# The tail of a Fourier layer: four passes over the image against one pipeline of 32 slots

## The chip, the cores and the metric

The kernel runs on one core of a Trainium2 chip. The metric is the device time of one execution in microseconds, here the median of three runs. A profiled execution of the same program gives the trace. In it a core has five engines that run their own instruction queues in order: TensorE (PE; PEld is its weight loads), VectorE (DVE), ScalarE (ACT), GpSimd (POOL) and SyncE (SP), which only issues transfers here. They wait for each other by semaphores.

## What is computed

Four layers on x of 2 x 128 x 128 x 64: row attention, a Fourier neural operator, and two triangle multiplications. The change lies in the second layer, the operator, behind its attention. The layer takes x1 as 256 images of 128 x 64 (two batches of 128); p is the attention's projected result and xn the normed x1. The tail is two spectral convolutions with norms:

```python
a   = inorm(p + xn)              # p + xn lies in m.Y; a = a1 * Y + b1
y   = inorm(a)                   # a2 * Y + b2
h   = gelu(inorm(spectral_conv(y, m0)) + m0_skip * y)
z   = inorm(spectral_conv(h, m1)) + m1_skip * h
out = x1 + a + inorm(z) * mon_w + mon_b
```

`inorm` takes mean and variance over each image; `spectral_conv` is a forward real FFT, a product with a table of 32 x 33 modes, and an inverse FFT. In the kernel each FFT is a chain of small matmuls with constant cosine and sine tables.

## The kernel before

The data live in two tiles of 128 partitions (batch and channel column) by 16384, `m.X` and `m.Y`. Work goes in 32 chunks of 512 columns (`CH`), four images of 128 columns each (`ROWS`). `fourier_operator` runs its stages one after the other, each in a block of its own that ends in a barrier of all engines. Behind `project_back` these are:

1. `image_moments`, `inverse_root` and some 128x128 column operations (L1778 to L1799): the scales of the first norms.
2. `convolve(..., first=True)`. Per chunk: ScalarE scales the images (`prepare`, L1585, recorded at the helper's L1458); TensorE does the **columns** (L1537), ScalarE copies them out (L1576), TensorE does the **modes** (L1545), VectorE multiplies with the table (`scale_modes`, L1506), TensorE does the inverse **rows** (L1367, L1368 in `inverse_rows`), ScalarE copies them out (L1601), TensorE does the **outputs** (L1556), VectorE copies them to `m.X` (L1512) and takes the statistics of each image (L1451). The loop runs the columns and modes of one chunk beside the rows and outputs of the chunk before; two sets of buffers alternate.
3. `norm_columns`: statistics of all 256 images to scale and shift, on VectorE, TensorE and ScalarE (a square root and a reciprocal).
4. `convolve(..., first=False)`: the same loop with normed images (`normed`), the skip term (`prepare`, L1498) and a gelu (L1593) ahead of the columns. SyncE stores the gelu's result to DRAM (`chunks_kept`).
5. `norm_columns`, then `second_skip`: SyncE loads the gelu's result again, ScalarE norms (L1458), VectorE adds (L1677) and takes statistics (L1451).
6. `norm_columns`, then `second_residual`: SyncE loads x1 (`x_kept`), ScalarE norms, GpSimd adds the two (L1712), VectorE adds to `m.Y` (L1723) and takes the statistics for the next layer (L1728).

Behind it `layer` lets GpSimd clear the layer's semaphores, and `group_norm_columns` aggregates (L305). The order on each engine is written out by hand; semaphores carry the dependences.

Of the kernel before, what the change touches and what calls it, by code (L numbers as in the profile page):

```python
# [22 lines left out]
F32 = mybir.dt.float32  # L23
F32R = mybir.dt.float32r
ALU = mybir.AluOpType
ACT = mybir.ActivationFunctionType
AX_X = mybir.AxisListType.X
ds = bass.ds

P = 128  # L30
# [32 lines left out]
def shape_constants():  # L63
# [29 lines left out]
    c["iw"] = iw.reshape(P, P)  # L93
    s0 = np.sqrt(2048.0)
# [1359 lines left out]
def scaled_images(act, tile, scale, shift, c, out):  # L1454

    chunk, scale, shift = tile[:, ds(c * CH, CH)], scale[:, ds(c * ROWS, ROWS)], shift[:, ds(c * ROWS, ROWS)]
    for r in range(ROWS):
        ins = act.activation(out[:, r, :], chunk[:, r * N:(r + 1) * N], ACT.Identity, scale=scale[:, r:r + 1], bias=shift[:, r:r + 1])  # L1458
    return ins


def convolve(nc, m, t, s, table, first):


    a = Arena(t.q_region, t.work.shape[1])
    stage, pre = a.take(2, ROWS, N), a.take(4, ROWS, N)
    u_sb = a.take(2, ROWS, 2 * B * NU)
    scaled = a.take(2, ROWS, B * NS)
    z_sb = a.take(2, CH)
    k = m.consts  # L1470

    def bank_u(par, half):
        return m.ps[2 * par + half][:, 0:2 * 2 * B * NU].rearrange("p (r u) -> p r u", r=2)

    def run(eng, step):

        step(0, 0)
        with eng.Fori(0, NCH // 4 - 2) as c4:
            for four in range(4):
                step(4 * c4 + 1 + four, (1 + four) % 4)  # L1480
        for c in range(NCH - 7, NCH):
            step(c, c % 4)

    def within(c, ahead):

        return not isinstance(c, int) or 0 <= c + ahead < NCH

    with nc.Block() as block:
        @block.vector
        def _(dve):  # L1490
            dve.sem_inc(s.cv_out, 2)
            dve.sem_inc(s.cv_done, 2)

            def prepare(c, four):
                dve.wait_ge(s.cv_part, c + 1)
                chunk, scale = m.Y[:, ds(c * CH, CH)], t.a2s[:, ds(c * ROWS, ROWS)]
                for r in range(ROWS):
                    last = dve.scalar_tensor_tensor(out=pre[:, four, r, :], in0=chunk[:, r * N:(r + 1) * N], scalar=scale[:, r:r + 1],  # L1498
                                                    in1=pre[:, four, r, :], op0=ALU.mult, op1=ALU.add)
                last.then_inc(s.cv_pre, 1)  # L1500

            def scale_modes(c, par):
                dve.wait_ge(s.cv_modes, c + 1)
                if not isinstance(c, int) or c >= 2:
                    dve.wait_ge(s.cv_z, c - 1)
                dve.tensor_tensor(scaled[:, par].rearrange("p r (s b) -> p r s b", b=B),  # L1506
                                  m.ps[4 + par][:, 0:ROWS * B * NS].rearrange("p (r s b) -> p r s b", r=ROWS, b=B),
                                  table.unsqueeze(1).unsqueeze(3).to_broadcast([P, ROWS, NS, B]), ALU.mult).then_inc(s.cv_scaled, 1)

            def finish(c, par):  # L1510
                dve.wait_ge(s.cv_out, c + 3)
                dve.tensor_copy(m.X[:, ds(c * CH, CH)], m.ps[6 + par][:, :]).then_inc(s.cv_done, 1)  # L1512
                dve.wait_ge(s.cv_done, c + 3)
                moments_of_rows(dve, m, m.X, c)

            def step(c, four):
                par = four % 2
                if not first and within(c, 3):
                    prepare(c + 3, (four + 3) % 4)
                if within(c, -1):  # L1520
                    finish(c - 1, 1 - par)
                if within(c, 1):
                    scale_modes(c + 1, 1 - par)

            for c in range(0 if first else 3):
                prepare(c, c)
            scale_modes(0, 0)
            run(dve, step)
            finish(NCH - 1, 1)

        @block.tensor
        def _(pe):
            def columns_to_modes(c, four):
                par = four % 2
                pe.wait_ge(s.cv_stage, c + 1)
                for r in range(ROWS):
                    mm = pe.matmul(bank_u(par, r // 2)[:, r % 2, :], (pre[:, four] if first else stage[:, par])[:, r, :], k["fw"][:, :],  # L1537
                                   start=True, stop=True)
                mm.then_inc(s.cv_u, 1)

            def modes(c, par):
                pe.wait_ge(s.cv_u_sb, 2 * c + 2)
                u = u_sb[:, par].rearrange("p r (i s b) -> p i r s b", i=2, b=B)
                for i, part in enumerate("ri"):
                    mm = pe.matmul(m.ps[4 + par][:, 0:ROWS * B * NS], k["fin_" + part][:, :], u[:, i, :, 0:NS, :],  # L1545
                                   start=(i == 0), stop=(i == 1))
                mm.then_inc(s.cv_modes, 1)
# [10 lines left out]
            def step(c, four):  # L1558
                par = four % 2
                if within(c, 1):  # L1560
                    columns_to_modes(c + 1, (four + 1) % 4)
# [874 lines left out]
```

## Time and profile before

| | us |
|---|---|
| median of three runs | 2366.71 (2366.04 to 2371.59) |
| profiled execution | 2368.85, its span 2366.8 |
| granted TensorE clock, mean | 0.909 of 2.4 GHz |
| busy over the whole span | PE 1873, DVE 1653, ACT 1583, POOL 480 |

The span is from the first to the last instruction; the profiled execution's own time is 2 us longer. Busy times of engines overlap. TensorE's clock is granted at two levels, 1.2 and 2.4 GHz; 0.50 and 1.00 in the tables.

### The profile page before, as it was taken

What the parts mean: (1) busy time and instruction counts of PE and PEld (TensorE: products, weight loads), DVE (VectorE), ACT (ScalarE), POOL (GpSimd) and SP (SyncE); (2) the same over time, 40 slices, a digit from 0 to 9 for tenths busy, and PEclk for the clock granted to TensorE, in tenths of its full rate; (3) what the DMA queues carried; (4) which work ended last, traced back from release to release, by engine and by line L of the source; (5) the groups of instructions that cost most, each with busy time, mean ns of one, the idle gap of its engine ahead of it and who ended that gap; (6) DMA issues with size and microseconds to landing.
All of it is one profiled execution on the core that took longest, in us unless ns stands there. A gap on an engine that the chain in (4) does not pass through costs nothing. (4 is left out here: it accounts for less than half of the span.)

```text
span 2366.8 us, 51522 instructions
## 1 busy us (share of the span) xinstructions
PE 1873.1 (79%) x14228; PEld 1407.5 (59%) x14228; DVE 1652.5 (70%) x4160; ACT 1582.7 (67%) x3907; POOL 480.1 (20%) x494
## 2 busy tenths in 40 slices
PE   3999638799988999999889698000878887689898
PEld 2666427688867999998467476000356632246643
DVE  5777777799957888886445477776668388357446
ACT  2777413388888888887767586853766564576776
POOL 1555231000000000001500000033257421136411
PEclk9999869799999999999989799555999999799999
DMA  4000100200000000000000011432312134222057
GB/s 161 1 0 0 55 0 0 116 27 0 0 0 1 1 0 0 0 0 1 0 1 0 19 71 54 138 94 58 120 71 84 44 124 124 89 87 89 27 182 243
DMA packets 65008, 123.36 MB, mean 52 GB/s; under 512 B 10672, under 2 KB 13744, under 8 KB 63280
## 3 DMA queue, kind: packets, MB, share of 16 engines
q1 hardware_dynamic: 60624, 121.51, 14.8%
q10 hardware_dynamic: 4320, 1.09, 0.2%
q8 instruction: 29, 0.48, 0.1%
q14 instruction: 35, 0.29, 0.0%
HBM read 63.85 MB, written 58.72 MB: 52 GB/s over the span
## 5 line engine op out<-in xcount | busy, mean ns | idle before, releaser
L1345 PE MATMUL bank<-l_pt,X 128*128 128x128 f32 x2176 | 266.0, 276 | 0.0
L1279 DVE SCALAR_TENSOR_TENSOR X<-X 128x256 f32<-128x256 f32 x544 | 227.1, 479 | 46.1 <-ACT X L1308 46.0
L1345 PEld LDWEIGHTS bank<-l_pt,X 128*128 128x128 f32 x2176 | 254.7, 193 | 0.0
L1308 ACT ACTIVATE X<-X 128x256 f32 (+1 forms) x544 | 231.9, 500 | 3.3 <-PEq L1160 3.3
L1387 POOL TENSOR_TENSOR Y<-Y,X 128x512 f32 x32 | 40.0, 1268 | 767.4 <-ACT X L1422 767.4
L1458 ACT ACTIVATE l_q<-X,l_pt 128x128 f32 (+1 forms) x384 | 157.1, 482 | 32.4 <-POOL l_q L1712 20.4
L1086 PE MATMUL bank<-X,l_q 128*128 128x128 f32 x1280 | 157.0, 279 | 9.6 <-DVE l_q L1040 9.6
L1086 PEld LDWEIGHTS bank<-X,l_q 128*128 128x128 f32 x1280 | 150.7, 195 | 10.8 <-DVE l_q L1040 9.9
L2091 PE MATMUL bank<-l_ws_parts,l_pj_high 64*128 64x256 f32 x1024 | 126.9, 307 | 29.8 <-POOL l_pj_low L2076 13.2
L1334 PE MATMUL bank<-c_eye,X 128*128 128x128 f32 x1088 | 142.9, 275 | 5.6 <-DVE X L1279 5.6
L314 PE MATMUL bank<-col,c_avg 128*128 128x2 f32 x8 | 2.3, 363 | 169.5 <-DVE col L307 169.5
L1040 DVE SCALAR_TENSOR_TENSOR l_q<-X,l_q 128x256 f32<-128x256 f32 x320 | 132.2, 479 | 4.4 <-ACT l_q L1115 3.9
L1115 ACT ACTIVATE l_q<-X 128x256 f32<-128x256 f32 x320 | 133.6, 493 | 0.0
L2091 PEld LDWEIGHTS bank<-l_ws_parts,l_pj_high 64*128 64x128 f32 x1024 | 89.4, 188 | 66.6 <-DVE Y L2112 28.2
L1334 PEld LDWEIGHTS bank<-c_eye,X 128*128 128x128 f32 x1088 | 123.2, 142 | 5.8 <-DVE X L1279 5.8
L1712 POOL TENSOR_TENSOR l_q<-l_q 128x512 f32<-128x512 f32 x32 | 40.5, 1266 | 416.1 <-DMA l_q<-x_kept 383.4
L2138 ACT ACTIVATE l_pj_sig<-bank 128x256 f32<-128x256 f32 x256 | 84.5, 382 | 60.0 <-PE bank L2091 59.6
L1317 ACT COPY X<-bank 128x512 f32<-128x512 f32 x136 | 79.7, 586 | 60.8 <-PE bank L1334 60.2
L574 ACT ACTIVATE l_probs<-bank,l_neg 128x128 f32<-128x128 f32 x256 | 90.7, 367 | 32.7 <-DVE l_neg L608 32.7
L2030 DVE SCALAR_TENSOR_TENSOR Y<-bank,l_shift,l_nz_rs 128x512 f32 (+1 forms) x64 | 58.8, 926 | 70.8 <-ACT l_nz_rs L2016 70.8
L1537 PEld LDWEIGHTS bank<-c_fw,l_q 128*128 128x128 f32 x512 | 72.3, 199 | 57.1 <-issue 21.5
L314 PEld LDWEIGHTS bank<-col,c_avg 128*128 128x128 f32 x8 | 2.0, 310 | 172.6 <-DVE col L307 172.6
(306 smaller groups left out, 5135.8 us busy)
## 6 DMA issues: line engine op xcount, KB each, us to landing
chunks_kept<-l_nz_x SPq DMA_DIRECT2D x64, 256.0 KB, 2.0
gates_kept<-l_pj_g SPq DMA_DIRECT2D x64, 256.0 KB, 2.0
l_ot_x<-chunks_kept SPq DMA_DIRECT2D x64, 256.0 KB, 3.4
l_ot_g<-gates_kept SPq DMA_DIRECT2D x64, 256.0 KB, 3.8
X<-in_x SPq DMA_DIRECT2D x4, 2048.0 KB, 14.3
x_kept<-Y SPq DMA_DIRECT2D x8, 1024.0 KB, 10.7
chunks_kept<-l_q SPq DMA_DIRECT2D x32, 256.0 KB, 2.0
l_q<-chunks_kept SPq DMA_DIRECT2D x32, 256.0 KB, 2.7
```

What stands on the lines that cost most here:

```text
L574: e = act.activation(probs[:, par, h, r, :], scored[h][:, r * N:(r + 1) * N], ACT.Exp, scale=scale, bias=neg[:, j:j + 1], accum_out=total[ ...
L1040: last = dve.scalar_tensor_tensor(out=left[:, three, a, :], in0=t.xs_flat[:, Q0 + 2 * a + 1, :], scalar=t.g[:, 2 * a + 1, ds(n, 1)], in1=l ...
L1086: mm = pe.matmul(m.ps[b][:, 0:N], left[:, three, a, b * N:(b + 1) * N], t.xd[:, a, b, :], start=(a == 0), stop=(a == tiles - 1))
L1115: ins = act.activation(left[:, three, a, :], t.xs_flat[:, Q0 + 2 * a, :], ACT.Identity, scale=t.g[:, 2 * a, ds(n, 1)])
L1279: last = dve.scalar_tensor_tensor(out=values[:, g % 2, n, :], in0=t.xs_flat[:, ds(2 * p + 1, 1), :].rearrange("p a n -> p (a n)"), scalar= ...
L1308: ins = act.activation(values[:, g % 2, n, :], t.xs_flat[:, ds(2 * p, 1), :].rearrange("p a n -> p (a n)"), ACT.Identity, scale=t.v[:, ds( ...
L1317: act.copy(v_sb[:, g % 2, 0, :], m.ps[2 * (g % 2)][:, :]).then_inc(s.av_sb0, 1)
L1334: mm = pe.transpose(m.ps[2 * (g % 2) + b][:, n * P:(n + 1) * P], values[:, g % 2, n, b * N:(b + 1) * N], m.consts["eye"][:, :])
L1345: mm = pe.matmul(m.ps[4 + 2 * par + b][:, 0:N], v_sb[:, g % 2, b, n * P:(n + 1) * P], t.pt[:, b, 4 * g + n, :], start=(g == 0 and n == 0), ...
L1458: ins = act.activation(out[:, r, :], chunk[:, r * N:(r + 1) * N], ACT.Identity, scale=scale[:, r:r + 1], bias=shift[:, r:r + 1])
L2091: mm = pe.matmul(m.ps[2 * h + b][:, r * 4 * C:(r + 1) * 4 * C], part[b * C:(b + 1) * C, four, token:token + N], ws_parts[b * C:(b + 1) * C ...
L2138: last = act.activation(sig[:, h, b].rearrange("p r q n -> p r (q n)"), halves[h][b][:, :, 2:4, :].rearrange("p r q n -> p r (q n)"), ACT. ...
```

## The change

Stages 2 to 6 become one function, `transforms`, with one block of 32 slots and a tail of six more, all written out (no hardware loops).

- **Two transforms in each slot.** `item(slot, lane)` says which: slots 0 to 3 do two chunks of the first convolution, slots 4 to 27 one of the first (lane 0, chunk slot + 4) and one of the second (lane 1, chunk slot - 4), slots 28 to 31 two of the second.
- **No scaling ahead of the first convolution:** it reads `m.Y` as it is, and the scale goes into the later coefficients. ScalarE, not VectorE, copies the outputs to `m.X` (`take_pixels`), and VectorE takes their statistics from PSUM (`pixels`).
- **Other matmul shapes.** Columns: for each image and batch a half of the partitions as weights, 68 moving columns. Rows: 16 matmuls with 32 columns of weights, each into 32 partitions. Outputs: four matmuls of 64 by 64 with 256 moving columns.
- **Coefficients in groups of four chunks.** Thirteen events (slots 2, 4, 8, ..., 28, 30, 32 to 35). An event covers up to three kinds at once (first norm, second norm, last norm): VectorE prepares (`squares`), TensorE averages (`averages`), VectorE reads (`take_averages`), GpSimd makes variances, VectorE makes a first guess of the inverse root (`seed`), and GpSimd refines it by three Newton steps and makes the coefficients. Each GpSimd step waits for the one before by a semaphore.
- **Later work hung onto slots.** `prepare` (p1 * Y + X) from slot 3; gelu from slot 3, which applies scale and shift itself; the skip term (`skip_term`) from slot 10, `weigh` (al * X + bt into one of four buffers `w`) from slot 13, `finish` from slot 16. Gelu's results stay in twelve SBUF buffers `g`; they no longer go through DRAM.
- **x1 is added by DMA:** after `weigh`, GpSimd issues a transfer that accumulates x1 into `w` (`residual`), and `finish` waits for it.

In the setup one column operation (`a2s`) gives way to three (`a2q`, `sb`, `cb`); two small constant tables are loaded more at the start; the layer has 69 semaphores to clear where it had 80.

The core of the diff (removed functions are in the listing above):

```diff
+SLOTS, TAIL = NCH, 6
...
+def prepared_in(slot):
+    if slot < 27:
+        return (slot - 3,) if slot >= 3 else ()
+    return (2 * slot - 30, 2 * slot - 29) if slot < 31 else ()
+
+def weighed_in(slot):
+    if slot < 34:
+        return (slot - 13,) if slot >= 13 else ()
+    return {34: (21, 22), 35: (23, 24, 25, 26), 36: (27, 28, 29, 30), 37: (31,)}[slot]
...
+            def columns(slot, lane):
+                n = 2 * slot + lane
+                convolution, c = item(slot, lane)
+                if convolution:
+                    pe.wait_ge(s.g, c + 1)
+                if n:
+                    pe.wait_ge(s.u_sb, 2 * n)
...
+                for r in range(ROWS):
+                    for b in range(B):
+                        half = slice(b * W, (b + 1) * W)
+                        mm = pe.matmul(u_banks[b][:, r * 2 * NU:(r + 1) * 2 * NU], source[half, r, :], k["fw_b"][half, :],
+                                       start=True, stop=True)
+                mm.then_inc(s.u, 1)
...
+            def rows(slot, lane):
+                n = 2 * slot + lane
+                pe.wait_ge(s.scaled, n + 1)
+                if n:
+                    pe.wait_ge(s.z_sb, n)
+                for b in range(B):
+                    for q in range(2):
+                        at = slice((2 * b + q) * H, (2 * b + q + 1) * H)
+                        for pair in range(2):
+                            for part in range(2):
+                                rows_of = slice((2 * pair + part) * 32, (2 * pair + part + 1) * 32)
+                                mm = pe.matmul(z_bank[rows_of, at], scaled[:, lane, b, 2 * pair + q, 1 - part:NS - part],
+                                               k["ih"][:, part * H:(part + 1) * H], start=True, stop=True)
+                mm.then_inc(s.z, 1)
...
+            columns(0, 0)
+            modes(0, 0)
+            for slot in range(SLOTS):
+                columns(slot, 1)
+                rows(slot, 0)
+                if slot in events:
+                    averages(slot)
+                modes(slot, 1)
+                outputs(slot, 0)
+                if slot + 1 < SLOTS:
+                    columns(slot + 1, 0)
+                rows(slot, 1)
+                if slot + 1 < SLOTS:
+                    modes(slot + 1, 0)
+                outputs(slot, 1)
...
+            take_columns(0, 0)
+            for slot in range(SLOTS):
+                take_columns(slot, 1)
+                take_rows(slot, 0)
+                if slot:
+                    take_pixels(slot - 1, 1)
+                for c in prepared_in(slot)[:-1]:
+                    gelu(c)
+                if slot + 1 < SLOTS:
+                    take_columns(slot + 1, 0)
+                take_rows(slot, 1)
+                for c in prepared_in(slot)[-1:]:
+                    gelu(c)
+                take_pixels(slot, 0)
+                for c in weighed_in(slot):
+                    weigh(c)
...
+            def residual(c):
+
+                pool.wait_ge(s.f_w, c + 1)
+                pool.dma_start(w[:, c % 4], m.x1[:, c * CH:(c + 1) * CH], accum_op=ALU.add).then_inc(m.sem_added[c % 4], 16)
...
+            for slot in range(SLOTS + TAIL):
+                if slot in events:
+                    variances(slot)
+                    inverse_roots(slot)
+                    coefficients(slot)
+                for c in weighed_in(slot):
+                    residual(c)
...
+            for slot in range(SLOTS):
+                if slot:
+                    pixels(slot - 1, 1)
+                if slot in events:
+                    squares(slot)
+                for c in prepared_in(slot)[:1]:
+                    prepare(c)
+                if slot in events:
+                    take_averages(slot)
+                scale_modes(slot, 1)
+                for c in prepared_in(slot)[1:]:
+                    prepare(c)
+                pixels(slot, 0)
+                if slot in events:
+                    seed(slot)
+                for which in added_in(slot)[:1]:
+                    add(which)
+                if slot + 1 < SLOTS:
+                    scale_modes(slot + 1, 0)
+                for which in added_in(slot)[1:]:
+                    add(which)
```

`added_in` gives two skip terms (slots 10, 11, 14, 15, 18, ...) or two finishes (slots 16, 17, 20, 21, ...) to a slot; the tail has four additions in each of its slots, first eight skip terms and four finishes mixed, then three times four finishes.

Three places in the programs, engine by engine. First ScalarE in the second convolution before (`l_q` holds copies and gelu results, `l_pt` the scales; one chunk is two column copies, a row copy, a gelu and four normed images):

```order
L1576 COPY l_q<-bank 128x272 x2
L1601 COPY l_q<-bank 128x512
L1593 ACTIVATE l_q<-l_q 128x512
L1458 ACTIVATE l_q<-X,l_pt 128x128 x4
L1576 COPY l_q<-bank 128x272 x2
```

and after, one full slot, from the row copy of lane 1 (L1665) over gelu (L1688), pixels (L1669) and weighing (L1678) to the next slot's column copies (L1661):

```order
L1665 COPY l_pt<-bank 128x512
L1688 ACTIVATE l_q<-l_pt 128x128 x4
L1669 COPY X<-bank 128x512
L1678 ACTIVATE l_pt<-X,l_pt 128x128 x4
L1661 COPY l_q<-bank 128x272 x2
L1665 COPY l_pt<-bank 128x512
L1669 COPY X<-bank 128x512
L1661 COPY l_q<-bank 128x272 x2
```

Between two column copies there now stand a row copy, eight activations of one image each and a pixel copy, or, in the other half of the slot, a row copy and a pixel copy alone.

Second, TensorE in a step before (modes, outputs, columns, and the first of the eight rows matmuls):

```order
L1545 MATMUL bank<-l_q,c_fin_i 128x264
L1556 MATMUL bank<-l_q,c_iw 128x512
L1537 MATMUL bank<-c_fw,l_q 128x136 x4
L1367 MATMUL bank<-c_ih,l_q 64x128
L1368 MATMUL bank<-c_ih,l_q 64x128
```

and after, in a slot with an event (rows L1607, averages L1630 and L1632, modes L1593, outputs L1617, columns L1582 of a chunk of the first convolution, read from Y):

```order
L1607 MATMUL bank<-c_ih,l_q 32x128 x16
L1630 MATMUL bank<-l_pt,c_avg 128x48 x2
L1632 MATMUL bank<-l_q,c_avg 128x48 x2
L1593 MATMUL bank<-l_q,c_fin_r 128x264
L1593 MATMUL bank<-l_q,c_fin_i 128x264
L1617 MATMUL bank<-l_pt,c_iw_b 64x256 x4
L1582 MATMUL bank<-c_fw_b,Y 128x68 x8
```

The order of the four kinds in a step stays; each is in more and smaller matmuls, and the averages come between rows and modes.

Third, GpSimd at the end of the program after (last Newton step and coefficients of event 35, then transfers that add x1; before, GpSimd had 32 additions L1712 there and no transfer):

```order
L1744 TENSOR_SCALAR l_q<-l_q 128x16
L1745 TENSOR_TENSOR l_q<-l_q 128x16
L1766 TENSOR_TENSOR l_pt<-l_pt,l_q 128x16
L1767 TENSOR_TENSOR l_q<-l_q,l_pt 128x16
L1768 TENSOR_TENSOR l_pt<-l_pt,l_q 128x16
L1720 DMA l_pt<-x_kept 128x512 x9
```

The last nine transfers, of chunks 23 to 31, stand behind the whole of event 35 in GpSimd's queue.

## Rows read from the trace of the kernel before

**Rows 1.** Stage table: us; busy PE, PEld, DVE, ACT, POOL; PEclk; DMA; GB/s.

```profile
1196.00:1325.00 129.00, 125.88 (x952) 95.70 (x952) 63.91 (x192) 85.08 (x213) 0.00 (x0) 0.98 0.00 1
...
1340.00:1474.00 134.00, 128.61 (x960) 98.03 (x960) 92.54 (x312) 102.33 (x246) 0.00 (x0) 0.96 0.17 63
...
1486.00:1545.00 59.00, 0.00 (x0) 0.00 (x0) 49.86 (x159) 51.51 (x126) 0.00 (x0) 0.50 0.48 140
...
1558.00:1635.00 77.00, 0.00 (x0) 0.00 (x0) 69.80 (x160) 49.84 (x122) 40.29 (x32) 0.50 0.36 101
```

**Rows 2.** Timeline, VectorE, end of setup: start, us, instruction, [idle before <- releaser].

```profile
1190.62 0.26 DVE L1799 TENSOR_SCALAR l_small<-l_small,c_row_sign 128x66 f32<-128x66 f32 x1
1198.85 0.43 DVE L1506 TENSOR_TENSOR l_q<-bank,l_small 128x264 f32<-128x264 f32 x1 [7.98 <-PE bank L1545]
```

**Rows 3.** Timeline, one step of the first convolution, all engines.

```profile
1262.83 0.32 PE L1367 MATMUL bank<-c_ih,l_q 128*64 128x128 f32 x1
...
1262.94 0.68 ACT L1576 COPY l_q<-bank 128x272 f32<-128x272 f32 x2 [0.73 <-PE bank L1537]
1262.98 0.87 DVE L1451 BATCH_NORM_STATS2 bst<-X  x4 [0.16 <-DVE X L1512]
...
1263.65 0.27 PE L1368 MATMUL bank<-c_ih,l_q 128*64 128x128 f32 x1
1263.86 0.71 PE L1545 MATMUL bank<-l_q,c_fin_r 128*128 128x264 f32 x2
1263.97 0.59 ACT L1601 COPY l_q<-bank 128x512 f32<-128x512 f32 x1 [0.36 <-PE bank L1368]
...
1264.46 1.65 ACT L1458 ACTIVATE l_q<-Y,l_pt 128x128 f32 x4
1264.85 1.02 PE L1556 MATMUL bank<-l_q,c_iw 128*128 128x512 f32 x2
1265.05 0.43 DVE L1506 TENSOR_TENSOR l_q<-bank,l_small 128x264 f32<-128x264 f32 x1 [1.20 <-PE bank L1545]
1265.71 1.09 PE L1537 MATMUL bank<-c_fw,l_q 128*128 128x136 f32 x8
...
1266.73 0.32 PE L1367 MATMUL bank<-c_ih,l_q 128*64 128x128 f32 x1
```

**Rows 4.** Timeline, VectorE, second convolution.

```profile
1385.24 1.14 DVE L1498 SCALAR_TENSOR_TENSOR l_q<-Y,l_pt,l_q 128x128 f32<-128x128 f32 x4 [0.80 <-ACT l_q L1458]
```

**Rows 5.** Timeline, VectorE, residual pass: first chunk, last chunk.

```profile
1559.28 1.96 DVE L1723 SCALAR_TENSOR_TENSOR Y<-Y,l_pt,l_q 128x128 f32 x4 [4.77 <-POOL l_q L1712]
...
1632.74 1.12 DVE L1723 SCALAR_TENSOR_TENSOR Y<-Y,l_pt,l_q 128x128 f32 x4
1634.04 0.69 DVE L1728 BATCH_NORM_STATS2 bst<-Y  x1 [0.18 <-DVE Y L1723]
```

**Rows 6.** Timeline, TensorE, row attention.

```profile
49.79 0.97 PEld L494 LDWEIGHTS bank<-l_k,l_q 64*128 64x128 f32 x16 [1.67 <-ACT l_probs L574]
...
52.40 1.06 PE L483 MATMUL bank<-l_wsv,l_rows 128*128 128x128 f32 x8
```

**Rows 7.** Groups of GpSimd: xcount | busy, mean ns | idle before.

```profile
L800 POOL TENSOR_TENSOR l_q<-l_q 128x96 f32<-128x96 f32 x4 | 1.8, 451 | 0.3
L800 POOL TENSOR_TENSOR X<-X 128x32 f32<-128x32 f32 x2 | 0.6, 306 | 0.2
```

**Rows 8.** DMA issues: KB each, median us to landing.

```profile
x_kept<-Y SPq DMA_DIRECT2D x8, 1024.0 KB, 10.7
chunks_kept<-l_q SPq DMA_DIRECT2D x32, 256.0 KB, 2.0
...
l_q<-x_kept SPq DMA_DIRECT2D x32, 256.0 KB, 2.7
```

**Rows 9.** Timeline, VectorE, behind the residual pass.

```profile
1641.25 1.02 DVE L305 BATCH_NORM_AGGREGATE col<-bst 128x2 f32<-128x192 f32 x1 [6.52 <-PEq L251]
```

**Rows 10.** Stage table, a piece of the first skip path.

```profile
700.00:720.00 20.00, 16.89 (x197) 12.35 (x198) 12.80 (x11) 20.00 (x29) 0.00 (x0) 1.00 0.00 0
```

More of the change, by code:

```diff
@@ L1451, in moments_of_rows @@
         dve.bn_stats(moments[:, r, :], chunk[:, r * N:(r + 1) * N])
[L1454 to L1486, printed above, removed]
-    with nc.Block() as block:
+SLOTS, TAIL = NCH, 6
@@ L1510, in finish @@
[L1510 to L1523, printed above, removed]
@@ L1525, in _ @@
-            for c in range(0 if first else 3):
-                prepare(c, c)
-            scale_modes(0, 0)
[L1528 to L1547, printed above, removed]
-            def rows(c, par):
-                pe.wait_ge(s.cv_scaled, c + 1)
-                inverse_rows(pe, m, par, scaled).then_inc(s.cv_z, 1)
-            def outputs(c, par):
-                pe.wait_ge(s.cv_z_sb, c + 1)
-                pe.wait_ge(s.cv_done, c + 1)
-                pe.matmul(m.ps[6 + par][:, :], k["iw"][:, :], z_sb[:, par], start=True, stop=True).then_inc(s.cv_out, 1)
[L1558 to L1561, printed above, removed]
-                rows(c, par)
-                if within(c, 1):
-                    modes(c + 1, 1 - par)
-                outputs(c, par)
-            columns_to_modes(0, 0)
-            modes(0, 0)
-            run(pe, step)
@@ new lines, in finish @@
+            def finish(c):
+                dve.wait_ge(m.sem_added[c % 4], 16 * (c // 4 + 1))
+                for r in range(ROWS):
+                    at = c * ROWS + r
+                    ins = dve.scalar_tensor_tensor(out=m.Y[:, at * N:(at + 1) * N], in0=m.Y[:, at * N:(at + 1) * N],
+                                                   scalar=t.a1[:, at:at + 1], in1=w[:, c % 4, r * N:(r + 1) * N],
+                                                   op0=ALU.mult, op1=ALU.add)
+                ins.then_inc(s.f_done, 1)
+                dve.wait_ge(s.f_done, c + 1)
+                dve.bn_stats(m.bst[:, c, :], chunk(m.Y, c))
@@ new lines, in _ @@
+            added_before = {slot: sum(name == "skip" for before in range(slot) for name, _ in added_in(before)) for slot in events}
+            step(dve, dve.memset(stat.rearrange("p a n s -> p (a n s)"), 0.0))
+            scale_modes(0, 0)
+            for slot in range(SLOTS):
+                if slot:
+                    pixels(slot - 1, 1)
[9 more added lines that the diff above has]
+                pixels(slot, 0)
+                if slot in events:
+                    seed(slot)
[5 more added lines that the diff above has]
+                    add(which)
@@ L1731, in fourier_operator @@
+            pixels(SLOTS - 1, 1)
+            for slot in range(SLOTS, SLOTS + TAIL):
+                if slot in events:
+                    squares(slot)
+                add(added_in(slot)[0])
+                if slot in events:
+                    take_averages(slot)
+                add(added_in(slot)[1])
+                if slot in events:
+                    seed(slot)
+                add(added_in(slot)[2])
+                add(added_in(slot)[3])
 def fourier_operator(nc, m):
```

456 lines of the change are left out of this document (274 added, 182 removed).

## The prediction

> **What bounds the kernel now.** I read the stage table first [rows 1]. The part that the change replaces runs from the end of the column setup [rows 2], at 1190.9 us, to the last statistics of the residual pass at 1634.7 us [rows 5]: 443.8 us. In it the two transform stages take 129 and 134 us, with TensorE busy for 126 and 129 of them and VectorE for 64 and 93. The two elementwise stages take 59 and 77 us with TensorE at nothing and VectorE busy for 50 and 70. Between the stages' edges in that table lie three gaps of 12 to 15 us (1325 to 1340, 1474 to 1486, 1545 to 1558) for statistics, square root, reciprocal and barriers. No engine is the bound of the whole: TensorE is for the transforms, VectorE afterwards, nobody in the gaps. Added up over the four stages, ScalarE is busy for 289 us, VectorE for 276 and TensorE for 254, so there is room for overlap.
>
> Then one step of the first transform, engine by engine [rows 3]. A step is 3.90 us (first rows matmul at 1262.83, next at 1266.73): rows to modes 1.03, modes to outputs 0.99, outputs to columns 0.86, columns to rows 1.02. TensorE never rests there; ScalarE's copies and VectorE's scaling lie under it.
>
> **What a slot costs afterwards.** A slot makes two such steps, and hangs on them the work of the later stages. I price each piece from a row.
>
> ScalarE, per slot: two column copies at 0.68, two row copies at 0.59, two pixel copies of the same 128x512 form at 0.59, from slot 3 a gelu and from slot 13 a weighing, each four 128x128 activations with scale and shift, 1.65 like those of now [rows 3]: 7.0 us when full.
>
> VectorE, when full: two pixel statistics 0.87 each, two scalings 0.43 [rows 3], a preparation 1.14 [rows 4], and two additions: a skip term is 1.14 + 0.16 + 0.87 = 2.17 us, a finish 1.12 + 0.18 + 0.69 = 1.99 [rows 3 to 5]. That is 8.1, and with a handover of 0.06 at seven places 8.5. The eviction copies have left it. GpSimd's small steps also cost it: four two-input operations that take 1.12 us alone took 1.96 beside GpSimd [rows 5], and some three such groups of a four-slot period fall under an event, so +0.3 a slot; the event's own five small operations are another 0.3. About 9.1. The statistics now read PSUM, which no row shows for this size: between 0.87 and four times 0.28 unoverlapped, 1.12; I take 0.87, since the longer figure would need starts that never overlap.
>
> TensorE, per step: the columns become 16 passes of 68 columns (each fp32 matmul counts as two passes) in two row tiles, the rows 32 passes in four column tiles, the outputs 8 passes of 256 in diagonal tiles. Tiles do run side by side: 16 passes of 128 columns in two row tiles started within 0.97 us, 0.058 each, and 8 full-width passes took 1.06 us, 0.11 each [rows 6]. The columns therefore lie between 0.45 (half of the present moving columns) and 0.93 (the same 16 weight loads at 0.058); I take 0.7 against 0.91 now. The rows lie between 0.86 as now (16 passes, two abreast, 0.054 each; four abreast would be 0.027) and 1.7 (32 at 0.054, if issuing sets the pace); I take 1.15, nearer to streaming, since every pace in these rows is the streaming one. Outputs as now if the two diagonal tiles run abreast. One more change of tile shape in a step at the 0.1 us that stands between the last rows pass and the first modes pass [rows 3]: 0.15 in all. So 3.90 - 0.2 + 0.3 + 0.15 = 4.15 a step, 8.3 a slot (6.9 to 9.9).
>
> The Trainium skill speaks against this packing twice, outside my sum. "TensorEngine Tiling (Array Packing)", Tiling Modes, says that a change of tiling mode drains TensorE; the 0.1 us gaps agree. "TensorE: Matmul & The Clock Gate", in its part on 56 against 53.3 ns, gives a sequencer cost of about 62 ns per matmul without hardware decode; by it the rows would take 32 x 0.062 = 2.0 us, above my upper end, and the paces of 0.054 and 0.058 do not bear it out so far.
>
> **The loop that sets a full slot.** In a full slot no engine is the bound by its load; a loop through two of them is. ScalarE's order is: rows copy of the second lane, gelu, pixels, weighing, then the column copy of the next slot's second lane; TensorE's modes wait for that copy, and behind them stand in order the outputs, the next columns and the next second-lane rows, for which ScalarE waits again. Priced from [rows 3]: rows start to rows copy 1.14, +0.3 for the longer rows = 1.45; ScalarE 0.59 + 1.65 + 0.59 + 1.65 + 0.68 = 5.16; copy end to modes 0.24; modes 0.99; outputs 0.86; columns 0.8. Sum 9.5 us, with TensorE idle for nearly 2 of them. VectorE at 9.1 is so close that its waits will fall into the loop at times; I add 0.4: **9.9 us** (9.0 to 10.4). From slot 3 to 12, without the weighing, the same loop is 7.9, under TensorE's 8.3, so 8.3 is the slot there.
>
> **The sum.**
> - Start to the first rows, with cold matmuls and a table load: 6 us (before, 8.0 from the setup to the first scaling [rows 2], with the first preparations ahead of it, which fall away).
> - Slots 0 to 12: 13 x 8.3 = 108. Slots 13 to 31: 19 x 9.9 = 188.
> - Slots 27 to 30 do two chunks of gelu and preparation: the extra gelu fits into ScalarE's wait of 1.7 us for the columns, VectorE pays about 1. Preparing chunk 28 asks for coefficients of event 28 one slot later. An event on GpSimd is 29 dependent steps at 0.31 (128x32; 0.45 at 128x96 [rows 7]) plus a semaphore round, some 0.36 each, 10.4 us: a stall of 2.6 once. Together 4.
> - The nine averages inside slots: eight passes at 0.11 [rows 6] between the column copy and the modes, so inside the loop: 9 x 0.9 = 8.
> - The tail after slot 31: eight skip terms and sixteen finishes, 8 x 2.17 + 16 x 1.99 = 49 us of VectorE. On top, stalls: finish 19 waits 3 for its addition, queued behind event 32 on GpSimd; finish 21 waits 2.5; the additions of chunks 23 to 31 all stand behind event 35 (19 steps, 6.1 us after VectorE's seed), which costs 8 before finish 23; then four buffers go round in finish 2.0 + weighing 1.65 + addition 5, 8.7 against 8.0, and the last adds 3. Sum 66.
> - Setup +0.7 for two more column operations; 11 fewer semaphores to clear, of 80 that take the 6.5 us ahead of the aggregate [rows 9]: -0.9.
>
> 380 us against 443.8: **-64**. The accumulating DMA is in no row. Its nearest are a load of the same size, 2.7 us, and a store, 2.0 [rows 8]; read, add and write are at least 2.7; at most I reckon 10.7, what a piece of four times the size took. I take 5 (load and store in turn, rounded up). In the slots up to 7 us of it are hidden, since a finish comes one to three slots after its weighing. The tail's bounds are 58 (addition 2.7, short event) and 85 (addition 10.7).
>
> The profiled execution took 2368.85 us; less 64 it is 2305. The median of the three runs is 2.1 lower, so I forecast **2303 us**. A difference under 0.3%, 7 us, cannot be told from none here.
>
> **The rivals.**
> - *The packing is as good as streaming allows* (columns 0.45, rows 0.86, addition 2.7). The light loop is 7.4, the full one 9.0, so that VectorE's 9.1 sets it; 6 + 96 + 173 + 3 + 6 + 58 = 342, so 2265. For it: every tiled pace seen equals streaming. 0.18.
> - *TensorE issues no faster than 0.054 a pass* (rows 1.7, columns 0.93). Slots of 9.9 and 10.4: 6 + 129 + 198 + 12 + 66 = 411, so 2334. For it: no row shows a quicker start. 0.14.
> - *Slower: GpSimd's accumulating additions.* Place: the finishes. Every four chunks they pass through the four buffers once, and above 7 us in the slots and 5 in the tail each us of landing is paid about once per group: with landing L, 4(L - 7) in the slots and about 3.2(L - 5) in the tail. At L = 15 that is +64, no gain; it decides from there, and at 22 it is 2417. For it: software makes these descriptors on the engine that also runs the events. Against: 2.7 us for the plain load. 0.09.
> - *Slower: the clock.* TensorE is granted 0.50, its 1.2 GHz level, in the elementwise stages, where it does nothing, and 0.96 to 0.98 in the transform stages, nearly all at 2.4 GHz [rows 1]. Were it granted 0.50 in the slots, its 4.1 us in the loop would double: slots of 14.0 and 16.6, 2303 + 19 x 4.1 + 13 x 8.3 = 2489. Against: busy for 16.9 of 20 us, so not without rests, it stayed at 1.00 [rows 10]; the longest rest in my loop is 2 us. 0.05.
> - *The overlap is lost to queues*, each engine waiting in turn so that a full slot is 12 to 13 us: near 2360, no change. For it: three engines at 83 to 92% in fixed order. 0.06.
>
> **How the numbers follow.** The forecast has 0.48: 2285 to 2325 on its own. The range joins the rival below to the crowded case above, 2258 to 2364; outside lie the low third of the first rival and the slow cases, 0.2. Faster: 0.48 + 0.18 + 0.14 and half of the crowded case, 0.82. Slower: additions, clock and a little more, 0.14. Same: 0.04.
>
> **What would show it.** In the changed profile: full slots of 9.5 to 10.4 us with TensorE waiting about 2 us for ScalarE's column copy ahead of the modes; light slots with TensorE unbroken at about 8.3; rows matmuls 1.0 to 1.3 us from first to last start; additions landed in about 4 us; the clock at 1.00 up to slot 31 and VectorE waiting for additions before finish 23. I am wrong if VectorE is the one that never waits in full slots (then the loop is shorter than I think), if rows take 1.7 us or more, if finishes in slots 16 to 31 wait for DMA, or if the tail is far from 66.

## The result, and the profile after

The changed kernel takes 2281.28 us (median, 2280.85 to 2289.48), beside 2368.24 for the kernel before (now the median of four runs, 2366.04 to 2371.59): a ratio of 0.9647 with the interval 0.9632 to 0.9662, faster by 87 us. Forecast were 2303 us and 64 us. The range held the time; the likeliest case's own range, 2285 to 2325, did not, by 4 us.

The stage table of the changed kernel answers to [rows 1] (us; busy PE, PEld, DVE, ACT, POOL; PEclk; DMA; GB/s). In order: start; slots 0 to 12; a slot of those first three; a slot from 3 to 12; slots 13 to 30; two full slots without an event; the last slot; the tail.

```profile
1189.83:1197.05 7.22, 5.94 (x36) 4.77 (x37) 0.97 (x2) 1.96 (x3) 0.00 (x0) 0.50 0.01 2
1197.05:1306.67 109.62, 103.17 (x1594) 73.90 (x1593) 56.90 (x225) 60.20 (x143) 19.27 (x84) 0.98 0.01 2
1206.30:1213.77 7.47, 7.47 (x122) 5.33 (x121) 2.65 (x10) 3.50 (x8) 0.00 (x0) 1.00 0.01 2
1247.34:1255.45 8.11, 7.54 (x123) 5.33 (x121) 3.69 (x15) 5.02 (x12) 0.00 (x0) 1.00 0.01 2
1306.67:1475.09 168.42, 144.29 (x2202) 102.33 (x2200) 135.01 (x507) 120.29 (x302) 49.86 (x161) 0.98 0.20 29
...
1386.24:1403.49 17.25, 15.21 (x242) 10.65 (x240) 16.16 (x65) 12.78 (x33) 1.72 (x2) 1.00 0.23 33
1475.09:1484.00 8.91, 4.51 (x86) 2.71 (x84) 7.61 (x34) 5.05 (x13) 2.81 (x7) 1.00 0.25 33
1484.00:1549.62 65.62, 7.44 (x32) 7.12 (x32) 47.63 (x165) 21.57 (x53) 28.74 (x89) 0.50 0.38 56
```

The stages add up to 359.8 us, where 443.8 stood before and 380 were forecast. So 84 of the 87 us are here; setup (+0.6) and clearing (-0.8) nearly cancel, and the other 3 lie in stages that the change doesn't touch. TensorE's own step shrank only from 3.90 us [rows 3] to 3.73, by the light slots; over 64 steps that is at most 11 us. The rest must come from running the later stages under the transforms and from the gaps between stages that are gone, but no run separates these parts. A full slot takes 8.62 us: VectorE is busy for 94% of it, TensorE for 88%, ScalarE for 74%.

Now the loop of a full slot, in TensorE's and ScalarE's timelines (start, us, instruction, wait ahead of it); they answer to [rows 3]. From the second lane's rows matmuls (1417.56) to the next slot's (1426.18):

```profile
1417.56 1.08 PE L1607 MATMUL bank<-c_ih,l_q 128*32 128x128 f32 x32
1418.57 0.71 PE L1593 MATMUL bank<-l_q,c_fin_r 128*128 128x264 f32 x2
...
1419.66 0.66 PE L1617 MATMUL bank<-l_pt,c_iw_b 64*64 64x256 f32 x8
1420.89 1.11 PE L1582 MATMUL bank<-c_fw_b,l_q 64*128 64x68 f32 x16 [0.57 <-ACT l_q L1688]
1421.93 1.08 PE L1607 MATMUL bank<-c_ih,l_q 128*32 128x128 f32 x32
1423.46 0.71 PE L1593 MATMUL bank<-l_q,c_fin_r 128*128 128x264 f32 x2 [0.45 <-ACT l_q L1661]
...
1424.54 0.66 PE L1617 MATMUL bank<-l_pt,c_iw_b 64*64 64x256 f32 x8
1425.14 1.11 PE L1582 MATMUL bank<-c_fw_b,Y 64*128 64x68 f32 x16
1426.18 1.08 PE L1607 MATMUL bank<-c_ih,l_q 128*32 128x128 f32 x32
```

```profile
1417.68 0.68 ACT L1661 COPY l_q<-bank 128x272 f32<-128x272 f32 x2 [1.93 <-PE bank L1582]
1418.71 0.59 ACT L1665 COPY l_pt<-bank 128x512 f32<-128x512 f32 x1 [0.36 <-PE bank L1607]
1419.19 1.65 ACT L1688 ACTIVATE l_q<-l_pt 128x128 f32<-128x128 f32 x4
1420.74 0.56 ACT L1669 COPY X<-bank 128x512 f32<-128x512 f32 x1
1421.21 1.65 ACT L1678 ACTIVATE l_pt<-X,l_pt 128x128 f32<-128x128 f32 x4
1422.76 0.65 ACT L1661 COPY l_q<-bank 128x272 f32<-128x272 f32 x2
```

The chain is unbroken: rows to row copy 1.15, ScalarE 4.70 (1418.71 to 1423.41; each instruction starts 0.1 before the one ahead of it ends), 0.05 to the modes, 1.08 to the outputs, 0.60 to the columns, 1.04 to the rows: 8.62. TensorE waits twice in it, 0.57 for gelu and 0.45 for the column copy, and ScalarE waits 1.93 in the other half of the slot.

The additions land in 4.3 us at the median (32 transfers):

```profile
l_pt<-x_kept POOLq DMA_DIRECT2D x32, 256.0 KB, 4.3
```

In the slots VectorE waits for three of them, 1.92, 1.78 and 1.74 us ahead of a finish hung onto slots 17, 21 and 25. In the tail it waits some 15 us for them. Its timeline shows the three longest waits, and GpSimd's the four additions that stood behind event 35:

```profile
1498.58 1.14 DVE L1835 SCALAR_TENSOR_TENSOR Y<-Y,l_pt 128x128 f32<-128x128 f32 x4 [2.94 <-DMA l_pt<-x_kept]
...
1519.45 1.14 DVE L1835 SCALAR_TENSOR_TENSOR Y<-Y,l_pt 128x128 f32<-128x128 f32 x4 [2.67 <-DMA l_pt<-x_kept]
...
1526.70 3.56 POOL L1720 DMA_DIRECT2D l_pt<-x_kept  x4 [0.57 <-POOL l_pt L1768]
1530.98 1.14 DVE L1835 SCALAR_TENSOR_TENSOR Y<-Y,l_pt 128x128 f32<-128x128 f32 x4 [7.58 <-DMA l_pt<-x_kept]
```

One slot falls out of the pattern: 29, with 15.17 us. The preparation of chunk 28 waited for event 28, gelu for it, and TensorE's columns 4.25 us for gelu. Then the clock stood near 0.50 for 6 us: TensorE's timeline (the rows take 1.93, not 1.08) and two rows of the stage table:

```profile
1457.43 1.98 PE L1582 MATMUL bank<-c_fw_b,l_q 64*128 64x68 f32 x16 [4.25 <-ACT l_q L1688]
1459.34 1.93 PE L1607 MATMUL bank<-c_ih,l_q 128*32 128x128 f32 x32
```

```profile
1457.40:1461.00 3.60, 3.57 (x48) 3.14 (x48) 2.23 (x8) 0.67 (x2) 0.00 (x0) 0.50 0.29 50
1461.00:1464.00 3.00, 3.00 (x20) 1.48 (x12) 0.63 (x3) 2.66 (x7) 0.00 (x0) 0.56 0.00 0
```

### The profile page after: what moved, and what is told of

Its sections match the earlier page's. It is cut to its first block and busy times, and to the rows that moved or that the text cites. A ratio compares the mean times of both kernels' runs of the same rounds, so it can differ in the third digit from the quotient of the medians.

```text
span 2279.6 us, 53126 instructions
## 1 busy us (share of the span) xinstructions
PE 1870.3 (82%) x16246; PEld 1397.2 (61%) x16246; DVE 1607.1 (70%) x4215; ACT 1487.1 (65%) x3680; POOL 539.6 (24%) x801
## 5 line engine op out<-in xcount | busy, mean ns | idle before, releaser
L2275 DVE TENSOR_TENSOR Y<-bank,l_pj_sig 128x128 f32 (+1 forms) x256 | 83.9, 328 | 28.6 <-ACT l_pj_sig L2301 28.1
L2275 DVE TENSOR_TENSOR X<-bank,l_pj_sig 128x128 f32 (+1 forms) x256 | 84.0, 328 | 24.2 <-ACT l_pj_sig L2301 24.0
L1291 DVE COPY X<-bank 128x512 f32<-128x512 f32 x136 | 93.0, 684 | 1.8 <-PE bank L1337 1.3
L2239 POOL TENSOR_TENSOR l_pj_low<-Y,l_pj_lowered 128x512 fp32r<-128x512 f32 x64 | 91.2, 1425 | 12.7 <-POOL l_pj_lowered L2236 12.7
```

Of the source, the lines that this page charges most:

```text
L1291: dve.tensor_copy(v_sb[:, g % 2, 1, :], m.ps[2 * (g % 2) + 1][:, :]).then_inc(s.av_sb1, 1)
L2239: pool.tensor_tensor(low[:, four].rearrange("p (r n) -> p r n", r=ROWS), rows(y, c), lowered[:, par].rearrange("p (r n) -> p r n", r=ROWS) ...
L2275: last = dve.tensor_tensor(channels(view, i, b), halves[h][b][:, :, q, :], sig[:, h, b, :, q, :], ALU.mult)
```

## Experiments

Each is an edit of the changed kernel. Slot times are the distances between the first rows matmuls of successive slots, read from one profiled execution of each run. From the last statistics of the layer to the end, where no edit reaches, these executions took between 730 and 736 us; so effects of a few us are read from the slots and the tail, and not from the times alone. On the chip of e11 the changed kernel ran again:

> The changed kernel once more, beside the version above on the same chip: 2281, full slots of 8.62.

2283.67 us, 0.9646 of before (0.9633 to 0.9659), full slots 8.62.

**e1: gelu out of the loop.**

```diff
-                for c in prepared_in(slot)[:-1]:
+                for c in prepared_in(slot)[:1]:
                     gelu(c)
                 if slot + 1 < SLOTS:
                     take_columns(slot + 1, 0)
                 take_rows(slot, 1)
-                for c in prepared_in(slot)[-1:]:
+                for c in prepared_in(slot)[1:]:
                     gelu(c)
```

> Only ScalarE's order changes: gelu moves from behind the second row copy of a slot to the first half of the slot, where ScalarE waits 1.9 us for TensorE. Loop theory (a full slot is a loop from the row copy over gelu, pixels, weighing and column copy on ScalarE, then modes, outputs, columns and rows on TensorE): gelu's 1.55 us leave the loop, 8.62 falls to 7.07, and the next limit decides, VectorE with some 8.1 us of work in a slot: full slots 8.1 to 8.3. Slots 3 to 12 fall from 8.10 to 7.46, TensorE without a rest, since the columns no longer wait for gelu. Together 10 x 0.64 + 15 x 0.4 = 12 us less, about 2269. Rival (VectorE, slowed by GpSimd, already sets the full slot): full slots stay at 8.6, only the light slots gain, about 2275.

2281.16 us, 0.9628 (0.9612 to 0.9644): no gain. Slots from 3 to 12 took 7.46 as expected (TensorE's timeline, slot 6):

```profile
1247.47 1.08 PE L1607 MATMUL bank<-c_ih,l_q 128*32 128x128 f32 x32
1251.20 1.08 PE L1607 MATMUL bank<-c_ih,l_q 128*32 128x128 f32 x32
1254.93 1.08 PE L1607 MATMUL bank<-c_ih,l_q 128*32 128x128 f32 x32
```

Full slots fell to 7.5 to 7.9, below what VectorE can keep up with, and then slots 12, 16, 18 and 24 took 11.5 to 12.9. In slot 16 VectorE was so late with the squares that the averages waited 1.49 us, and behind that wait the clock fell (timeline, then stage table; the second half of the averages, 0.60 in the changed kernel, took 0.95):

```profile
1327.81 0.64 PE L1630 MATMUL bank<-l_pt,c_avg 128*128 128x48 f32 x4 [1.49 <-DVE l_q L1862]
1328.27 0.95 PE L1632 MATMUL bank<-l_q,c_avg 128*128 128x48 f32 x4
```

```profile
1324.00:1328.00 4.00, 2.52 (x58) 2.01 (x51) 3.77 (x17) 2.83 (x7) 0.86 (x1) 1.00 0.25 29
1328.00:1332.00 4.00, 4.00 (x22) 2.49 (x21) 1.40 (x5) 1.65 (x4) 1.22 (x5) 0.57 0.23 43
```

In slots 12, 18 and 24 it also stood near 0.50 for 3 us or more. So gelu was in the loop, as the theory says; the gain in the full slots went to VectorE's arrears and to the clock behind them. The expectation missed both.

Slot 12 also shows that the wait alone does not decide on the clock. In e1 (first two rows) and in e9 (last two), whose slots 9 to 11 take the same times, TensorE waited 1.41 us for the squares. Behind it the columns took 1.98 in e1, at the 1.2 GHz level, and 1.11 in e9, at 2.4 GHz; the slot took 12.94 in the one and 10.45 in the other.

```profile
1292.16 0.64 PE L1630 MATMUL bank<-l_pt,c_avg 128*128 128x48 f32 x4 [1.41 <-DVE l_q L1862]
...
1295.12 1.98 PE L1582 MATMUL bank<-c_fw_b,Y 64*128 64x68 f32 x16
```

```profile
1295.17 0.64 PE L1638 MATMUL bank<-l_pt,c_avg 128*128 128x48 f32 x4 [1.41 <-DVE l_q L1881]
...
1297.72 1.11 PE L1590 MATMUL bank<-c_fw_b,Y 64*128 64x68 f32 x16
```

**e2: weighing out of the loop.** `weigh` goes ahead of `take_columns(slot + 1, 0)`, except in slots with two gelus.

> Only ScalarE's order changes: weighing, not gelu, moves to the first half of the slot. Loop theory: the loop over the column copy falls from 8.62 to 7.07, but a second loop stays, rows, row copy, gelu, columns, and it is that of the slots 3 to 12, 8.10. So full slots 8.1 to 8.3, and slots 3 to 12 unchanged at 8.10: 15 x 0.4 = 6 us less, about 2275. Rival (VectorE sets the full slot): 8.6 stays, no change.

2280.91 us, 0.9629 (0.9613 to 0.9645). The second loop is there to 0.01 us: slot 15 took 8.11.

```profile
1323.91 1.08 PE L1607 MATMUL bank<-c_ih,l_q 128*32 128x128 f32 x32
...
1332.02 1.08 PE L1607 MATMUL bank<-c_ih,l_q 128*32 128x128 f32 x32
```

But slots 13, 17, 21 and 25 took 9.1 to 9.3 (8.1 to 8.6 in the changed kernel): there the early weighing waits for the event of the slot ahead. Slots 13 to 30 gained 1.8 us in all, not the 6 expected, and within what the times can tell from none.

**e3: VectorE made lighter.**

```diff
-                moments(by_pair(chunk(m.X, c)), 2, c).then_inc(s.t_bn, 1)
+                dve.bn_stats(stats_at(2, c)[:, 0, :], m.X[:, c * CH:c * CH + N]).then_inc(s.t_bn, 1)
...
-                dve.bn_stats(m.bst[:, c, :], chunk(m.Y, c))
+                dve.bn_stats(m.bst[:, c, :], m.Y[:, c * CH:c * CH + N])
```

> Leaves work out: the statistics behind the skip term cover one image of four, those behind the finish 128 of 512 elements. VectorE has some 0.6 us less to do in a full slot (8.1 to 7.5). Loop theory: full slots stay at 8.62, since VectorE is not in the loop; only the tail gains, 4 to 8 of the 12 us that its eight skip terms and sixteen finishes lose, since its waits for additions and events stay: about 2275. Rival (VectorE sets the full slot): full slots fall to about 8.0 and the time by 9 us more, about 2266.

2277.32 us, 0.9607 (0.9591 to 0.9623). The kernel leaves out part of the statistics. Full slots without an event stayed at 8.62 (slot 23: 1387.99 to 1396.61), so VectorE at 94% did not set them, and the rival falls. Slots with an event did get shorter: 16, 20 and 24 took 9.51 instead of 9.8 to 9.9, since the squares came sooner, and slots 13 to 30 lost 2.1 us in all. The stretch from slot 31's first rows to the last statistics lost 4.2 us.

```profile
1387.99 1.08 PE L1607 MATMUL bank<-c_ih,l_q 128*32 128x128 f32 x32
...
1396.61 1.08 PE L1607 MATMUL bank<-c_ih,l_q 128*32 128x128 f32 x32
```

**e4: GpSimd's order in the tail.**

```diff
+                early = slot in (32, 34, 35)
                 if slot in events:
                     variances(slot)
+                    if early:
+                        for c in weighed_in(slot):
+                            residual(c)
                     inverse_roots(slot)
                     coefficients(slot)
-                for c in weighed_in(slot):
-                    residual(c)
+                if not early:
+                    for c in weighed_in(slot):
+                        residual(c)
```

> Only GpSimd's order in the tail changes: the additions of chunks 19, 21, 22 and 23 to 26 are issued between the variances and the Newton steps of events 32, 34 and 35, where GpSimd waits for VectorE's seed anyway, not behind the event. If the queue is what makes VectorE wait (2.9 us ahead of finish 19, 7.6 ahead of finish 23), these waits go and the tail falls from 66 to about 56 us: about 2271. Rival (landing itself, or the four issues of 0.9 us that now stand ahead of the last Newton steps, cost as much): the waits move behind finish 26, and the time falls by less than 4 us.

2273.65 us, 0.9589 (0.9573 to 0.9605). From slot 31's rows to the last statistics 63.9 us instead of 74.5, as expected: it was the queue. The longest wait left is 1.98:

```profile
1521.67 1.16 DVE L1840 SCALAR_TENSOR_TENSOR Y<-Y,l_pt 128x128 f32<-128x128 f32 x4 [1.98 <-DMA l_pt<-x_kept]
```

**e5 and e6: the order of small matmuls.** In `rows` the loops over `pair` and `part` go outside those over `b` and `q`; in `outputs`, `pair` goes outside `q`.

> Only the order of the 16 rows matmuls changes: the four that write the same 32 partitions follow one another, where so far four different column tiles followed one another. If four tiles abreast are what makes the rows 1.01 us (32 passes at 0.032), they now take 32 x 0.054 = 1.7 or more, 0.7 us more in each step: slots 0 to 2 from 7.47 to 8.9, slots 3 to 12 from 8.10 to about 9.5, full slots from 8.62 by 0.7 (one of the two rows is in the loop) to 1.4: 13 x 1.4 + 18 x 0.7 = 31 us, about 2312. Rival (each pass is paced by its weight load or its issue, whatever the tile): nothing changes.

> Only the order of the four outputs matmuls changes: the two that read the same half of the partitions follow one another, where so far the two diagonal tiles alternated. If the diagonal tiles run abreast now, they then take turns: 0.60 becomes 0.86 (eight passes of 256 columns at 0.107, as for the outputs of before), 0.26 more a step: slots 0 to 2 from 7.47 to 8.0, 3 to 12 by 0.5, full slots by 0.26, together 11 us, about 2292. Rival (they never ran abreast; 0.60 is eight passes in sequence): nothing changes.

e5 took 2352.27 us, 0.9926 (0.9909 to 0.9942): 71 us slower than the changed kernel, more than twice what was expected. One light step of it (TensorE's timeline):

```profile
1211.11 2.46 PE L1607 MATMUL bank<-c_ih,l_q 128*32 128x128 f32 x32
1213.50 0.71 PE L1593 MATMUL bank<-l_q,c_fin_r 128*128 128x264 f32 x2
```

The rows take 2.39 us instead of 1.01, 0.075 a pass instead of 0.032. So the rotation over four column tiles is what makes them quick. What sets 0.075 was not told apart. The 0.054 that was expected is the pace of two abreast; full-width passes of 128 columns take some 0.11 [rows 6].

e6 took 2281.33 us, 0.9634 (0.9614 to 0.9655), every slot as before, the outputs 0.60 in either order. That they would take turns was wrong. The expected 0.86 was mispriced too: before, a pass of 512 columns took 0.43 us (two in 0.86 [rows 3]), so eight of 256 one after the other would be some 1.7 us by estimate. By that 0.60 speaks for tiles that overlap in either order, but no run forces them apart. The Trainium skill, "TensorEngine Tiling (Array Packing)", Tiling Modes, counts four independent tiles of 64 by 64; 0.60 in either order agrees with that as far as it goes. The trace of before already had this form: row attention runs the same four tiles with 256 columns, busy for 0.66 us as the outputs are now (TensorE's timeline of before).

```profile
53.39 0.66 PE L458 MATMUL bank<-l_rows,l_wsk 64*64 64x256 f32 x8
```

**e7: no addition of x1.** `residual` does nothing, and `finish` waits for `s.f_w`.

> Leaves out the addition of x1: no transfer, and finish waits for the weighing alone. The theory that the additions cost time only in the tail: slots stay at 8.62 (VectorE's waits for them there, 5 us in all, are off the loop), the tail loses 13 to 16 us, about 2267. Rival (issues of 0.9 us on GpSimd and the traffic slow the slots too): full slots 8.4 or less and the time below 2262.

2270.25 us, 0.9581 (0.9565 to 0.9597). The kernel leaves out x1. Full slots stayed (1388.36 to 1396.99, 8.63); behind slot 31's rows 58.4 us instead of 74.5. By this stretch the additions cost 16 us, all in the tail; the time fell by only 11, and in the profiled execution the stages behind took 5.6 us longer than in that of the changed kernel.

**e8 to e11: a faster version.** e8 is e4 with another order on ScalarE (`first` moves gelu as in e1, but in slots 3 to 11 alone; `weigh_first` puts the weighing ahead of `take_columns(slot + 1, 0)`) and two changes on VectorE; `first_norm_steps` counts GpSimd's steps up to the coefficients of the first norm:

```diff
+                first = 1 if slot < 12 else len(prepared_in(slot)) - 1
+                weigh_first = slot < 27 and slot % 4 != 1
...
-                dve.wait_ge(s.coef, event_for(0, c))
+                dve.wait_ge(s.pool_step, first_norm_steps[c // 4])
...
+                if slot == 28:
+                    seed(slot)
                 pixels(slot, 0)
```

> A version meant to be faster, same work: gelu in the first half in slots 3 to 11 only (8.10 to 7.46, 9 x 0.64 = 6 us), weighing in the first half from slot 14 on except where its coefficients are just being made (8.62 to 8.10 in 9 slots, 5 us), the tail's additions ahead of the Newton steps (10 us), preparation of a group waits for its own coefficients only, not for the end of the event, and the seed of event 28 comes earlier (the wait of 4.25 us in slot 29 becomes 1 to 2, and with it the 3 us behind it in which the clock stood at 0.50 may go: 2 to 6 us). 23 to 27 us less: 2254 to 2258. If an evenly full VectorE is the next limit, the slots keep 8.5 and it is about 2265.

2262.19 us, 0.955 (0.9534 to 0.9566), 4 us above the expected 2254 to 2258. Light slots 7.47, full ones 8.10, slot 29 10.19; but 14, 18, 22 and 26 took 8.6 to 9.1. The slots behind 13, 17, 21 and 25 hold the weighing that stayed late (8.62); the rest goes with VectorE's waits of 2.33, 2.25 and 2.13 us for additions that GpSimd issues behind events 16, 20 and 24. In the changed kernel these waits were nearly as long, but its slots of 8.62 did not feel them. The first one (VectorE's timeline):

```profile
1342.90 1.14 DVE L1854 SCALAR_TENSOR_TENSOR Y<-Y,l_pt 128x128 f32<-128x128 f32 x4 [2.33 <-DMA l_pt<-x_kept]
```

e9 changes `early` to slots 16, 20, 24, 32, 34, 35; e10 also puts `averages` behind `modes(slot, 1)` and `take_averages` behind `scale_modes(slot, 1)`; e11 leaves event 28 out of that.

> The version of e8, and the additions of chunks 3, 7 and 11 go ahead of the Newton steps of events 16, 20 and 24. In e8 VectorE waited 2.3 us for the addition of chunk 3 behind event 16, and the slot behind it, 18, took 9.08 (22: 9.02, 26: 8.89) where its neighbours took 8.10. If VectorE, being late, is what stretches slots 18, 22 and 26, these fall to 8.1 to 8.5: 2 to 3 us less, about 2260. Rival (two skip terms in these slots are too much for VectorE anyway): less than 1 us.

2259.29 us, 0.9542 (0.9520 to 0.9564); slots 18, 22 and 26 fell to 8.62 and slots 13 to 30 from 162.9 to 159.8. Only 1.1 of these some 3 us lie in the three slots that the expectation named. Another 1.9 lie in slots 27 and 28: in e8 the clock had fallen to 0.50 in slot 27, behind a wait of TensorE of 1.38 us, and in e9 it did not, behind one of 1.05; and in slot 28 the squares came 0.6 us sooner.

> The version of e9, and the averages of an event stand behind the modes, not ahead of them, on TensorE, and their reading behind the scaling on VectorE. In e8 TensorE waited 1.4 us for VectorE's squares ahead of the averages in an event slot (9.8 us where its neighbours took 8.1). That wait then lies under the modes, and slots 12, 16, 20, 24 and 28 lose 0.8 to 1.4 us each, slots 2, 4 and 8 about 0.3 (there is no wait there): 5 to 8 us less than e9, about 2254. Rival (the event itself starts later, so that its coefficients are late): the gain comes back as waits for coefficients in slots 13 and 29, under 3 us less.

2258.86 us, 0.9541 (0.9523 to 0.9559). Slots 16, 20 and 24 fell from 9.8 to 8.93, slot 29 rose from 10.10 to 12.81. Expected were 5 to 8 us less than e9; by the times it is the same, as the rival says.

> The version of e10, with event 28 alone in the order of e9 (averages ahead of the modes), since the preparation of chunk 28 waits for its coefficients. In e10 slots 12, 16, 20 and 24 fell from 9.8 to 8.9 (12: from 10.45 to 9.50), but slot 29 rose from 10.1 to 12.8. If the late start of event 28 did that, slot 29 goes back to 10.1 and the rest stays: 2.5 us less than e10 and 3.5 less than e9, about 2256. Rival (slot 29 was late for what piled up in the slots ahead of it): it stays at 12 to 13 and the time at 2258.5.

2256.60 us, 0.9530 (0.9517 to 0.9543): 27 us below the changed kernel on the same chip. Its median is the lowest, but the intervals of e8 to e11 overlap, and the times do not tell them apart. In the profiled execution slot 29 went back to 10.17, as expected, but not for the reason given. TensorE's wait there was hardly shorter than in e10, 1.49 us against 1.62; behind the one the clock fell, behind the other it did not. First e10 (timeline, then stage table):

```profile
1444.43 1.67 PE L1590 MATMUL bank<-c_fw_b,l_q 64*128 64x68 f32 x16 [1.62 <-ACT l_q L1696]
1446.03 1.93 PE L1615 MATMUL bank<-c_ih,l_q 128*32 128x128 f32 x32
```

```profile
1444.40:1450.00 5.60, 5.57 (x56) 4.08 (x56) 2.25 (x8) 2.64 (x7) 0.51 (x1) 0.54 0.33 47
```

and e11:

```profile
1442.01 1.11 PE L1590 MATMUL bank<-c_fw_b,l_q 64*128 64x68 f32 x16 [1.49 <-ACT l_q L1698]
1443.05 1.08 PE L1615 MATMUL bank<-c_ih,l_q 128*32 128x128 f32 x32
```

```profile
1442.00:1447.60 5.60, 5.02 (x84) 3.81 (x88) 4.44 (x15) 4.07 (x11) 0.49 (x1) 1.00 0.31 47
```

That execution is the fastest of e11's five (2253.52 to 2258.35), with the highest mean clock, 0.937 against 0.932 to 0.936. So the clock in slot 29 may differ from one execution of e11 to the next, and the 2.6 us of that slot are not shown to be the reordering's.

## Why the prediction was right, and where it was wrong

- **The loop that sets a full slot: right in its mechanism, too large in its price.** This term holds nearly all of the 20 us by which the sum (380) missed 359.8. Forecast 9.5 and 0.4 for VectorE's waits, measured 8.62, below the stated 9.0 to 10.4. Rows to row copy 1.15 instead of 1.45; ScalarE 4.70 instead of 5.16, since its instructions overlap by 0.1; the handover 0.05 instead of 0.24; outputs 0.60 instead of 0.86; against it modes 1.08 for 0.99 and columns 1.04 for 0.8. TensorE waits 0.45 for the column copy and 0.57 for gelu, where nearly 2 for the copy was forecast. The 0.4 for VectorE did not come: e3 takes work from VectorE, and no slot without an event moves. Over 19 slots 1.28 us each is 24.
- **Slots 3 to 12: right by number (8.10 for 8.3), wrong by reason.** TensorE was not unbroken; it needs 7.47 and waits 0.6 for gelu. This second loop was not in the prediction, so the number came near by luck: a step priced too high made up for a wait that was left out. e1 takes gelu out and gets 7.46; e2 leaves it in and gets 8.11 in the full slots too. Slots 1 and 2, ahead of the first gelu, take 7.47 but for the averages; slot 0 takes 9.25, since the clock stood at 0.50 in its first part, which the sum had put at the start alone.
- **TensorE's pieces.** A step is 3.73, not 4.15. Rows 1.01, between the 0.86 of streaming and the 1.15 taken; e5 shows that the tiles decide it. Columns 1.04, above the whole stated range of 0.45 to 0.93: twice as many matmuls of half the width gained nothing on the 1.02 of before [rows 3]. Outputs 0.60, below the 0.86 taken; that price came from the full-width matmuls of before, and row attention had the nearer row, shown at e6. By the Trainium skill's 62 ns a matmul without hardware decode ("TensorE: Matmul & The Clock Gate", the part on 56 against 53.3 ns) the rows would be 2.0 us, counted by passes as in the prediction; at 0.032 a pass the trace does not show that cost.
- **VectorE 9.1: too high.** 8.08 in a full slot without an event (16.16 over two). The statistics from PSUM cost 0.87 to 0.89 as taken, and beside GpSimd's small steps a finish rises from 1.12 to 1.29 or 1.44, not to 1.96 as in [rows 5].
- **Event 28: too low.** The stall was forecast at 2.6, and the clock at 1.00 up to slot 31. TensorE waited 4.25, the clock fell, and slot 29 took 6.5 more than the 8.62 of a full slot. That the clock would fall behind this wait was no term of the sum.
- **The averages: near.** 0.9 in slots 4 and 8 as forecast, 1.2 in the full ones, where VectorE's squares come late; with VectorE's lighter load in e3 they cost 0.9 there too.
- **The tail: right, 66 forecast and 65.6 measured,** with the wait ahead of finish 23 (8 and 7.58) and ahead of finish 19 (3 and 2.94) where they were placed. e4 and e7 confirm that GpSimd's queue makes them.
- **Start, setup, clearing.** 7.2 for 6; +0.6 for +0.7; 5.73 us ahead of the aggregate, 0.8 less than in [rows 9], for 0.9.
- **The rivals.** The first (packing as good as streaming) came nearest by its time, 2265, and had the light slot, 7.4, but not the reason: columns and rows are slower than it says, and VectorE does not set the full slot. The issue floor of 0.054 a pass is refuted by the rows. The additions land in 4.3 us and cost nothing in the slots, as e7 shows, though finishes there did wait for them, which the prediction had named as a sign of being wrong. The clock did not stay at 0.50: past slot 0 it fell once, in slot 29. The overlap was not lost to queues: a full slot takes 8.62, not 12 to 13.

## What to carry to other kernels

When several engines pass work round in a fixed order, price the loop as start-to-start distances from the rows of before, and look for a second loop through another wait of the same engine before calling an engine the bound. What leaves a loop helps only up to the load of the next engine: past that, its arrears come back in one piece (e1). e8, which moves gelu in the light slots alone and weighing in the full ones, kept a more even pace and was faster, though it changes other things too. Work that only waits for a queue, as the additions did, is moved ahead of the long chain in that queue.

## What the runs showed of the hardware

- Sixteen matmuls with 32 columns of weights each took 1.01 us when successive ones wrote different column tiles (the changed kernel) and 2.39 when four in a row wrote the same (e5).
- The clock fell to its 1.2 GHz level behind waits of TensorE of 4.25 us (the changed kernel), 1.62 (e10), 1.49 and 1.41 (e1) and 1.38 (e8), and stayed at 2.4 GHz behind others of 1.49 (e11) and 1.41 (e9). The length of one wait alone does not decide it here; what does was not tried.
- An accumulating transfer of 256 KB landed in 4.3 us at the median, and its issue held GpSimd for 0.9 (the changed kernel).
